# Attention, top-k adjacency and a routed feed-forward on one core: all similarity matrices at the start, routing of three batches in common operations

**Profile.** The page is one execution under the profiler, slowest core; times in us unless marked ns, Lnnn a source line. Parts: engine busy times, 40 slices in busy tenths (PEclk is TensorE's granted clock), DMA queues, the critical chain, the costliest instruction groups (busy, mean ns, idle before and its releaser), DMA issues.

```text
span 511.5 us, 8131 instructions
## 1 busy us (share of the span) xinstructions
PE 410.0 (80%) x2720; PEld 354.3 (69%) x2720; DVE 338.7 (66%) x846; ACT 282.5 (55%) x523; POOL 270.0 (53%) x250
## 2 busy tenths in 40 slices
PE   6207149398687979797967699999999999999991
PEld 2003138257674868586866599999999999999991
DVE  0797769788878889685376256666666666666630
ACT  3475366845467744622762266666666666666631
POOL 2039762736847394954327515555555555555322
PEclk9756558899897989798989599999999999999997
DMA  7400240010421011014205658899989888888633
GB/s 246 142 1 1 82 161 1 1 43 1 132 96 41 2 51 75 1 42 129 109 2 155 237 158 251 249 251 246 251 230 247 238 238 241 241 242 233 146 42 41
DMA packets 26701, 67.69 MB, mean 132 GB/s; under 512 B 3280, under 2 KB 3536, under 8 KB 26672
## 3 DMA queue, kind: packets, MB, share of 16 engines
q1 hardware_dynamic: 19504, 50.58, 30.2%
q0 software_dynamic: 7168, 16.78, 16.2%
HBM read 50.57 MB, written 16.78 MB: 132 GB/s over the span
## 4 chain that ended last, share of the span: by engine, by line
PE 56%; DVE 25%; ACT 5%; POOL 5%; issue 4%; DMA 2%; DVEq 0%; POOLq 0%; SPq 0%; ACTq 0%
PE gu_bank L418 11%; PE gu_bank L419 11%; PE gu_bank L420 11%; PE y_bank L418 4%; PE y_bank L420 4%; PE y_bank L419 4%; DVE adj L1023 4%; PE bank_t L407 4%; DVE above L851 3%; PE bank_t L402 2%; DVE below L964 1%; PE bank_s L467 1%; DMA xn<-xn_rows,slot_token 1%; DVE x_sb L1037 1%; ACT signs L633 1%
## 5 line engine op out<-in xcount | busy, mean ns | idle before, releaser
L418 PE MATMUL gu_bank<-xT_hi,w_hi 128*128 128x256 f32 (+1 forms) x576 | 163.4, 284 | 1.5 <-DVE xT_lo L1145 1.5
L419 PE MATMUL gu_bank<-xT_lo,w_hi 128*128 128x256 f32 (+1 forms) x576 | 161.8, 281 | 0.0
L420 PE MATMUL gu_bank<-xT_hi,w_lo 128*128 128x256 f32 (+1 forms) x576 | 161.5, 280 | 0.0
L1395 POOL DMA_INDIRECT out<-y_sb,slot_token x32 | 68.6, 2145 | 95.3 <-ACT y_sb L788 90.4
L1158 DVE TENSOR_TENSOR w_lo<-w_raw,w_hi 128x1408 fp32r<-128x1408 f32 (+1 forms) x48 | 80.7, 1683 | 43.2 <-ACT w_hi L617 43.1
L418 PEld LDWEIGHTS gu_bank<-xT_hi,w_hi 128*128 128x128 f32 (+1 forms) x576 | 105.7, 183 | 3.3 <-issue 2.4
L419 PEld LDWEIGHTS gu_bank<-xT_lo,w_hi 128*128 128x128 f32 (+1 forms) x576 | 105.6, 183 | 1.2 <-issue 0.5
L420 PEld LDWEIGHTS gu_bank<-xT_hi,w_lo 128*128 128x128 f32 (+1 forms) x576 | 105.6, 183 | 0.0
L617 ACT ACTIVATE w_hi<-w_raw 128x1408 fp32r<-128x1408 f32 (+1 forms) x51 | 71.5, 1410 | 0.2 <-issue 0.2
L594 ACT ACTIVATE silu_g<-gu_bank 128x256 f32<-128x256 f32 (+1 forms) x72 | 27.5, 382 | 71.2 <-PE gu_bank L420 70.9
L418 PE MATMUL y_bank<-w_hi,hidden_hi 128*128 128x512 f32 x144 | 59.5, 413 | 7.9 <-POOL hidden_lo L1353 7.9
(11 more groups left out here) (174 smaller groups left out, 718.4 us busy)
## 6 DMA issues: line engine op xcount, KB each, us to landing
w_raw<-in_W1T SPq DMA_DIRECT2D x16, 704.0 KB, 5.4
w_raw<-in_W3T SPq DMA_DIRECT2D x16, 704.0 KB, 6.3
w_raw<-in_W2T SPq DMA_DIRECT2D x16, 512.0 KB, 5.0
x_sb<-in_x SPq DMA_DIRECT2D x4, 1024.0 KB, 6.7
xn_rows<-xn SPq DMA_DIRECT2D x4, 1024.0 KB, 8.1
out<-y_sb SPq DMA_DIRECT2D x8, 512.0 KB, 3.1
w_raw<-in_W2T SPq DMA_DIRECT2D x16, 192.0 KB, 5.5
ctx_sb<-in_ctxT SPq DMA_DIRECT2D x4, 256.0 KB, 3.6
```

The costliest lines, as they stand in the source:

```text
L418: nc.tensor.matmul(dst, w[0], v[0], start=first, stop=False)
L419: nc.tensor.matmul(dst, w[0], v[1], start=False, stop=False)
L420: return nc.tensor.matmul(dst, w[1], v[0], start=False, stop=last)
L1395: nc.gpsimd.indirect_dma_start(out=out_rows[:, :], out_offset=bass.IndirectOffsetOnAxis(ap=slot_token[:, at:at + 1], axis=0), in_=y_sb[e % ...
```

**Starting point.**

| what | us |
|---|---|
| time, median of 3 (lowest to highest) | 512.55 (512.38 to 513.21) |
| the profiled execution: its time, its span | 513.38, 511.5 |
| span until the first adjacency starts | 41.3 |
| from there to the second, third and fourth adjacency | 55.1, 56.4, 54.6 |
| from the fourth adjacency to the end of the span | 304.1 |

**Task.**

```python
x = x + xattn(ctx_512, layernorm(x), Wq, Wk, gamma_raw)
x = x + ffn(layernorm(x), gate_w, gate_b, W1, W3, W2, Ws1, Ws3, Ws2)

def xattn(h, adj_raw, Wq, Wk, gamma_raw):            # 4 x 512 x 128
    Q, K = h @ Wq.T, h @ Wk.T                        # 4 heads, summed below
    sim = einsum('bhnd,bhmd->bnm', Q, K) / (sqrt(d) * H)
    threshold = top_k(sim, int(0.3 * n))[0][:, :, -1:]
    A = sigmoid(sim) * (sim >= threshold)
    A = (A + swapaxes(A, -1, -2)) * 0.5
    return (1 - sigmoid(gamma_raw)) * adj_raw + sigmoid(gamma_raw) * A

def ffn(x, ...):                                     # 2048 tokens, E = 16, I = 352, CAP = 256
    scores = sqrt(softplus(xt @ gate_w.T))
    _, idx = top_k(scores + gate_b, 2)
    w = take(scores, idx) / sum
    pos = place of the pair among the pairs of its expert, in order of tokens
    valid = pos < CAP
    buf[e, pos] += xt                                # for valid pairs
    out = (silu(buf @ W1.T) * (buf @ W3.T)) @ W2.T   # per expert
    y = sum over k of out[e, pos] * w * valid
    shared = (silu(xt @ Ws1.T) * (xt @ Ws3.T)) @ Ws2.T
    return y + shared
```

**Change tried.**

- All four similarity matrices are made before the first residual, in four buffers (two of them lie in memory that the weights of the first expert take later). TensorE's transposes of the first adjacency come behind all of them.
- Routing leaves the search loop. After the last residual the twelve tiles of batches 0 to 2 are routed in common operations (`rank`, `choose`, `find_slots`), and those of batch 3 alone. `mark_slots` still runs once per batch; the slot tables are summed in one bank of PSUM. Counts before a tile are now bf16 matmuls over the masks instead of a chain of VectorE additions.
- In the first stage the row sums of x run between the counts. Statistics of the next similarity matrix are taken ahead of the residual. The transposes of the adjacency move behind the first third of the next `gate_up`.
- The low parts of the first expert's weights move from VectorE to GpSimd; the loads of the second expert's weights move behind the last store of the shared block.

The core of the diff follows. For ScalarE, VectorE and GpSimd only lines that stand after the change are shown; what they replace is in the kernel above.

```diff
@@ -57,27 +57,14 @@
 
 
     order = []
-
-    def attn(b):
+    for b in range(batches):
         order.extend([("t0", ("q", b)), ("t1", ("k", b))])
         order.extend((f"t{j % 2}", ("sim", b, j)) for j in range(4))
-
-    attn(0)
-    attn(1)
-    order.extend((f"t{j % 2}", ("adjT", 0, j)) for j in range(4))
     for b in range(batches):
+        order.extend((f"t{j % 2}", ("adjT", b, j)) for j in range(4))
         order.extend((f"t{j % 2}", ("xT", b, j)) for j in range(4))
-        if b:
-            order.append(("s", ("table", b - 1)))
         order.extend([("s", ("gate", b)), ("s", ("logit", b))])
-        if b + 1 < batches:
-            order.extend((f"t{j % 2}", ("adjT", b + 1, j)) for j in range(4))
-        if b + 2 < batches:
-            attn(b + 2)
-        if b == batches - 1:
-            order.append(("s", ("spare",)))
-        order.append(("s", ("place", b)))
-    order.append(("s", ("table", batches - 1)))
+    order.extend([("s", ("place", 0)), ("s", ("spare",)), ("s", ("place", 1)), ("t1", ("table",))])
     seen, turns = {}, {}
     for bank, name in order:
...
+            load_context(2)
+            load_context(3)
+
+            sp.wait_ge(adj_ready, NT)
+            load_batch(3)
...
-                if b == B - 1:
-                    load_w13(sp, W1T[1], W3T[1], w_split, 0)
-                    load_w2(sp, W2T[1], w_split, 0)
...
+            load_w13(sp, W1T[1], W3T[1], w_split, 0)
+            load_w2(sp, W2T[1], w_split, 0)
...
+            def places(g):
+
+                pe.wait_ge(mask_ready, g + 1)
+                dst, done = take(("place", g))
+                lo, hi = ((0, EARLY), (EARLY, TILES))[g]
+                nc.tensor.matmul(dst[:, 0:(hi - lo) * E], upper16[:, :], mask[:, lo:hi, :], start=True, stop=False)
+                for t in range(hi - 1):
+                    to = max(t + 1, lo)
+                    last = nc.tensor.matmul(dst[:, (to - lo) * E:(hi - lo) * E], ones16[:, :],
+                                            mask[:, t, :].unsqueeze(1).to_broadcast([P, hi - to, E]),
+                                            start=False, stop=t == hi - 2)
+                last.then_inc(done, 1)
...
@@ -513,37 +519,41 @@
                 down(n, r)
             pe.wait_ge(consts_ready, 1)
-            attention(0)
-            attention(1)
+            for b in range(B):
+                attention(b)
             turn_adjacency(0)
-            for b in range(B):
+            for b in range(B - 1):
                 batch_rows(b)
-                if b:
-                    slot_table(b - 1)
                 gate(b)
                 if b == 0:
                     pe.wait_ge(shared_split, 2)
                 gate_up(2 * b, 0, 1, range(1))
                 turn_logits(b)
                 gate_up(2 * b, 0, 1, range(1, MI))
-                if b == B - 1:
-                    spare_tokens()
                 if b == 0:
                     pe.wait_ge(shared_split, 3)
                 down(2 * b, 1)
-                if b + 1 < B:
-                    turn_adjacency(b + 1)
-                if b + 2 < B:
-                    attention(b + 2)
-                if b + 1 < B:
-                    gate_up(2 * b + 1, 1, 1)
-                    places(b)
-                    down(2 * b + 1, 1)
+                gate_up(2 * b + 1, 1, 1, range(1))
+                turn_adjacency(b + 1)
+                gate_up(2 * b + 1, 1, 1, range(1, MI))
+                down(2 * b + 1, 1)
+            batch_rows(B - 1)
+            gate(B - 1)
+            gate_up(SHARED - 2, 0, 1, range(1))
+            turn_logits(B - 1)
+            gate_up(SHARED - 2, 0, 1, range(1, MI))
+            places(0)
+            down(SHARED - 2, 1)
             gate_up(SHARED - 1, 1, 1, range(1))
-            places(B - 1)
-            gate_up(SHARED - 1, 1, 1, range(1, MI))
+            spare_tokens()
+            slot_table(0)
+            gate_up(SHARED - 1, 1, 1, range(1, 2))
+            slot_table(1)
+            gate_up(SHARED - 1, 1, 1, range(2, MI))
+            places(1)
+            slot_table(2)
+            down(SHARED - 1, 1)
             slot_table(B - 1)
-            down(SHARED - 1, 1)
             expert_rows(SHARED, 0, 1)
...
+            def softplus_part(at):
+                act.preload_act_table_set("natural_log_exp_and_others")
+                chained(nc.scalar.activation(soft[:, at, :], logit[:, at, :], ACT.Abs))
+                chained(nc.scalar.activation(soft[:, at, :], soft[:, at, :], ACT.Exp, scale=-1.0))
+                nc.scalar.activation(soft[:, at, :], soft[:, at, :], ACT.Ln, bias=1.0).then_inc(soft_ready, 1)
+            def roots(g, at):
+                act.wait_ge(score_ready, g + 1)
+                chained(nc.scalar.activation(rough[:, at, :], score[:, at, :], ACT.Ln))
+                nc.scalar.activation(rough[:, at, :], rough[:, at, :], ACT.Exp, scale=0.5).then_inc(rough_ready, 1)
...
+            attention(0)
+            count(0, 0)
+            row_sums(0, 0, range(0, 2))
+            count(0, 1)
+            row_sums(0, 0, range(2, NT))
+            count(0, 2)
+            row_sums(0, 1, range(0, 2))
+            count(0, 3)
+            row_sums(0, 1, range(2, NT))
+            tanhs(0)
+            act.wait_ge(pads_ready, 1)
+            for k in range(3):
+                weight_high(k, 1, 1, shared_hi_ready)
+                attention(k + 1)
+            row_sums(1, 0)
+            count(1, 0)
+            row_sums(1, 1)
+            for b in range(B - 1):
                 if b:
+                    count(b + 1, 0)
+                batch_rows_high(b, (0, 1))
+                count(b + 1, 1)
+                batch_rows_high(b, (2, 3))
+                count(b + 1, 2)
+                logits_turned(b)
+                hidden_values(2 * b, 0)
+                count(b + 1, 3)
+                logits_kept(b)
                 hidden_values(2 * b, 1)
                 hidden_high(2 * b, 0)
+                tanhs(b + 1)
                 hidden_values(2 * b, 2)
                 hidden_high(2 * b, 1)
                 hidden_high(2 * b, 2)
                 result(2 * b)
                 if b + 2 < B:
                     row_sums(b + 2, 0)
+                else:
+                    act.wait_ge(adj_ready, NT * 2)
+                    softplus_part(slice(0, EARLY))
+                    roots(0, slice(0, EARLY))
                 for m in range(MI):
                     hidden_values(2 * b + 1, m)
                     if m:
                         hidden_high(2 * b + 1, m - 1)
                     if m == 0 and b + 2 < B:
+                        row_sums(b + 2, 1)
                 hidden_high(2 * b + 1, MI - 1)
                 result(2 * b + 1)
+            b = B - 1
+            batch_rows_high(b, (0, 1))
+            batch_rows_high(b, (2, 3))
+            logits_turned(b)
+            logits_kept(b)
+            softplus_part(slice(EARLY, TILES))
+            roots(1, slice(EARLY, TILES))
+            for m in range(MI):
+                hidden_values(2 * b, m)
+                if m:
+                    hidden_high(2 * b, m - 1)
+            hidden_high(2 * b, MI - 1)
+            act.wait_ge(adj_ready, NT * B)
+            weight_high(0, 0, 2, w_hi_ready)
+            result(2 * b)
+            weight_high(1, 0, 2, w_hi_ready)
+            for m in range(MI):
+                hidden_values(2 * b + 1, m)
+                if m:
+                    hidden_high(2 * b + 1, m - 1)
+            hidden_high(2 * b + 1, MI - 1)
+            given(("spare",))
+            weight_high(2, 0, 2, w_hi_ready)
+            result(2 * b + 1)
...
+            def rank(g, lo, hi):
+                n, at = hi - lo, slice(lo, hi)
+                dve.wait_ge(rough_ready, g + 1)
+                chained(nc.vector.reciprocal(soft[:, at, :], rough[:, at, :]))
+                chained(nc.vector.tensor_tensor(soft[:, at, :], soft[:, at, :], score[:, at, :], ALU.mult))
+                chained(nc.vector.tensor_tensor(score[:, at, :], soft[:, at, :], rough[:, at, :], ALU.add))
+                chained(nc.vector.scalar_tensor_tensor(out=biased[:, at, :], in0=score[:, at, :], scalar=0.5,
+                                                       in1=bias_b[:, :].unsqueeze(1).to_broadcast([P, n, E]),
                                                        op0=ALU.mult, op1=ALU.add))
+                for t in range(lo, hi):
+                    last = nc.vector.max(best[:, t, :], biased[:, t, :])
                 chained(last)
+                for t in range(lo, hi):
+                    last = nc.vector.max_index(best_i[:, t, :], best[:, t, :], biased[:, t, :])
                 chained(last)
+                chained(nc.vector.tensor_copy(choice[:, :, at], best_i[:, at, 0:2].rearrange("p j k -> p k j")))
+            def choose(lo, hi):
+                n, at = hi - lo, slice(lo, hi)
+                chained(nc.vector.tensor_tensor(onehot[:, :, at, :],
```

(132 more changed lines are left out.)

259 lines of the change are left out of this document (54 added, 205 removed).

**Forecast.** Until the fourth adjacency a chain through VectorE was taken to bound the kernel. Periods -14, start +2, tail +1 and second expert's later load +0.5 summed to -10.5 us, giving 502 us, within 493 to 512.

**After the run.** New time over old: 1.055, so slower.

The changed kernel takes 539.01 us (median of 4, 536.75 to 540.51), against 512.88 us for the kernel before beside it; the ratio is 1.055, with a 95% interval of 1.050 to 1.061. It is slower by 26 us. The span of its profiled execution is 534.6 us, against 511.5 us.

A forecast was written before the change was run, and what follows sets the result against it.

The forecast's parts named there:

- The periods: Second and third period between adjacencies: routing leaves VectorE's chain, saving 7 us on each, 14 us together.
- one wait of some 4 us, for the rows: In each of these periods VectorE would idle some 4 us where it routed, awaiting the batch's transposed rows.
- The tail: Behind the last residual: three batches' slot marks and twelve tiles' choice, in fewer, wider operations; about as long, 1 us charged.
- The start: Before the first searches: two more similarity matrices delay the first transposes to near 58 us; mostly given back, 2 us charged.
- The row sums in earlier gaps: At the start, ScalarE's row sums, which the first searches waited for, move earlier and give back most of the delay.
- The second expert's loads: Loads of the second expert's weights come later; 0.5 us charged.
- the loop of experts: The stretch running the experts was claimed to stay as it was, with no term in the sum.
- The strongest other side: A start keeping its 12 us and a routing tail 10 us longer, against 14 us saved: about 520 us; slower had 0.11.

**Why the prediction was wrong.**

502 us was predicted, in a range of 493 to 512, with 0.84 for faster; 539.0 us was measured, 1.055 of the time before.

**The main cause.** The change took 11.5 us and 10.3 us of routing out of two periods (a period runs from one adjacency to the next), and at the same time moved ScalarE's first counts, and the searches that need them, behind the odd half of the shared block. The freed time became waiting: the two periods took 56.4 and 59.4 us, where they had taken 56.4 and 54.6 us, while the routing's price at the end was paid in full, with a tail behind the last adjacency of 85.5 us where it was 68.5 us. With only the order of the searches put back, the periods fell to 47.3 and 47.6 us and the time from 539.0 to 515.3 us: these 23.7 us are the largest effect that any single edit had. That is still 1.009 of the time before (1.005 to 1.012), so the tail, left as it was, is a second cause and enough to keep the kernel from being faster. With two edits for the tail and none for the searches, GpSimd's new work given back to VectorE and TensorE's order changed, the kernel took 528.5 us; with all three 505.0 us, 0.987 of the time before (0.983 to 0.991).

**The periods: -14 us predicted, +4.8 us measured. This step failed, by 18.8 us, the most of all.** That routing sat in the chain was right, and so was the size: 11.5 us in the one period and 10.3 us in the other. But the sum counted only VectorE's instructions and one wait of some 4 us, for the rows. It did not follow ScalarE's program, where the first count now stands behind the copy of the odd half's result: VectorE waited 8.76 us for that count, and 1.8 and 3.4 us more for the fourth, which stands behind the first third of the even half. So late, the last part of the threshold ran beside GpSimd's sigmoid, and one pair of its operations took 3.95 us for 1.29 us. Between the third and the fourth adjacency another 2.3 us are idle time ahead of the adjacency (3.48 us for 1.22 us) that the profile puts down to issue and that no run explains. With the searches early VectorE does wait for the rows, 4.98 and 4.19 us, as was forecast, and the gain is 9.1 and 7.0 us against the kernel before, 16 us in all, close to the 14 us that were put down.

**The tail: +1 us predicted, +17.0 us measured. This step failed too, by 16.0 us.** It took fewer and wider operations for a tail about as long. Two things in the diff were not priced. GpSimd now computes the low parts of the first expert's weights while VectorE marks slots: operations of 0.42 us took 3.45 and 3.70 us, one of 1.23 us took 3.93 us. Putting these low parts back on VectorE shortened the tail by 8.6 us, although VectorE then has them to do. The Trainium skill, "SBUF — State Buffer", section "Who interferes with whom", states that a VectorE instruction with two inputs in SBUF contends with a GpSimd instruction that reads SBUF. The trace agrees, with 3.45 us for 0.42 us. And TensorE's program has the spare tokens in the middle of the last shared half, so it idled 12.0 us and VectorE then waited 6.4 us for the last places; taking that order away brought 2.3 us alone and 2.5 us on top of the other. The 5.9 us that remain of the 17.0 us were not isolated. A wait of 8.9 us for the places of the first three batches, which TensorE makes behind another part of the shared block, stands in the trace of the tail, and no edit touched it.

**The start: +2 us predicted, -1.1 us measured.** The size held, the reason only in part. The transposes began 9 us later (55.4 for 46.2 us), and all of it came back. The row sums in earlier gaps, which the step named, account for the last 2.7 us; 6.3 us were back before the first search already. About half of that came from the next matrix's statistics, which now stand before VectorE's wait for the transposes. The other half was luck: an operation that had taken 3.10 us beside GpSimd took 0.16 us. The step counted neither.

**The second expert's loads: +0.5 us predicted, +2.4 us for the stage measured.** The size was off, and the later loads are not the cause on the whole. With them the first expert's rows were ready 4.0 us sooner behind the slots' tokens, and the second expert took at most 2 us longer (15.5 us to the third, where the others took 13.5 us). Moved forward again, in the kernel with the three edits, the loads delayed these rows, and the time went from 505.0 to 507.0 us. The loss lies in the loop of experts, which was put down as unchanged: each further expert took TensorE 13.5 us where it took 13.2 us, some 4 us over 13 of them. Why is open.

**The strongest other side.** It was named as a start that keeps its 12 us and a tail that lengthens by 10 us, about 520 us. The tail did lengthen, by more; the start did not, and that the saving itself could fail was not weighed.

**What to carry to other kernels.**

Work taken out of a chain shortens it only if what follows can start earlier: for each operation that moves up, follow every engine that feeds it through its own program to the instruction that it stands behind. Here a count of 1.5 us cost 8.8 us, because it stood behind a result that waited for another engine. Moving elementwise work to an idle engine is not free if its operations hold up those of the busy one, as 3.45 us for 0.42 us shows here: look at what runs at the same time, and not only at the busy shares.

**What the runs showed of the hardware.**

- The stretching is not in proportion to the work. Small operations wait as long as large ones: 256 elements per partition took 3.45 us and 3.70 us for 0.42 us beside a GpSimd operation of 4.0 and 4.3 us, and ended 0.3 us behind it; a threshold pair took 3.95 us for 1.29 us. GpSimd waits in its turn. Its operation at 253.00 us began while VectorE's of 252.71 us ran for its usual 1.23 us, to 253.94 us, and took 4.01 us; the same shape took 3.16 us at 50.76 us, where VectorE stood idle. Read so, the two engines took turns, whole operations at a time.

```profile
50.76 3.16 POOL L1304 TENSOR_TENSOR w_lo<-w_raw,w_hi 128x1408 fp32r<-128x1408 f32 x1
```

- A stall of TensorE was paid again behind it. After 11.99 us of idling the 16 matmuls of a slot table took 3.71 us, and 1.92 us for the next table. By windows of the kernel after, the granted clock was 0.50 of full speed in the last 9.4 us of the idling and still 0.50 in the 6.6 us behind it, in which TensorE was busy throughout, and 1.00 in 12.0 us from 279 us on. These are the two levels, 1.2 and 2.4 GHz.

```profile
262.00:271.40 9.40, 0.00 (x1) 0.01 (x1) 9.22 (x37) 0.00 (x0) 2.83 (x2) 0.50 0.02 8
271.40:278.00 6.60, 6.60 (x59) 6.60 (x60) 5.53 (x26) 0.00 (x0) 0.00 (x0) 0.50 0.00 0
279.00:291.00 12.00, 12.00 (x100) 10.95 (x98) 5.61 (x9) 4.20 (x9) 6.49 (x6) 1.00 0.00 1
```
